# Smaller first input blocks, a rotation table sent in 32 rows and spread by lane exchange, and zeroed values moved to GpSimd

## The edit

The block tables: the table of angles leaves its block of 128 rows and goes in 32 rows (block r, 32 KB), and the partners' weights of the first layer leave the first blocks.

```diff
 PACKS = {
-    "a": (("x0", D), ("ident", 128)),
-    "b": (("ctx0", S), ("wk0", 2 * D)),
-    "c": (("rope0", 2 * 128), ("hmask", PER_ROW), ("pick", PER_ROW)),
-    "q": (("wq0", 2 * D),),
-    "d": (("x1", D), ("ctx1", S), ("identb", 64)),
-    "e": (("x2", D), ("x3", D), ("ctx2", S), ("ctx3", S), ("wv0", D)),
+    "a": (("x0", D), ("ident", 128), ("hmask", PER_ROW), ("pick", PER_ROW)),
+    "b": (("ctx0", S), ("wk0", D)),
+    "r": (("angles", 2 * 128),),
+    "q": (("wq0", D),),
+    "d": (("x1", D), ("ctx1", S), ("wk0_partner", D)),
+    "e": (("x2", D), ("x3", D), ("identb", 64)),
+    "v": (("ctx2", S), ("ctx3", S), ("wv0", D), ("wq0_partner", D)),
...
-            for p in "acdfgi":
+            for p in "ardefgi":
+                if p == "r":
+                    sp.wait_ge(angles_zeroed, 1)
+                    sp.dma_start(packs[p][0:128:APART, :], t[f"pack_{p}"]
+                                 ).then_inc(loaded[p], 16)
+                    continue
...
-            first_table(); second_queue("bqejh"); ...
+            first_table(); second_queue("bqvjh"); ...
```

```diff
-                for i in range(2):
+                for i in range(2 if j else 1):
...
+            def zero_angles():
+                dve.memset(angles, 0.0).then_inc(angles_zeroed, 1)
+            def spread_angles():
...
+                dve.stream_shuffle(rope0[:, :, :].rearrange("p a t -> p (a t)"), angles, SAME_ANGLE).then_inc(rope_ready, 1)
...
+                if j == 0:
+                    dve.tensor_tensor(ktmp[j][:, :, :], bank("k", j)[:, 0:128].unsqueeze(1).broadcast_to([128, 2, 128]),
+                                      rope[L], ALU.mult).then_inc(k_turning, 1)
+                    return
...
+            def partner_k():
...
+                dve.stream_shuffle(kbias[0][:, 0, :], ktmp[0][:, 1, :], PARTNER).then_inc(k_partner, 1)
...
+                    dve.tensor_tensor(K[L][:, 0, :], ktmp[j][:, 0, :], kbias[0][:, 0, :], ALU.subtract
+                                      ).then_inc(k_ready, 1)
...
-            zero_values(); norm_stats(0, 0); norm_moments(0, 0); normalise(0); rotate_k(0); rotated_k(0)
-            rotate_q(0); norm_stats(0, 1); rotated_q(0); norm_moments(0, 1); rotate_k(1); rotated_k(1)
+            zero_angles(); norm_stats(0, 0); norm_moments(0, 0); spread_angles(); normalise(0); rotate_k(0); partner_k(); rotated_k(0)
+            rotate_q(0); partner_q(); norm_stats(0, 1); rotated_q(0); norm_moments(0, 1); rotate_k(1); rotated_k(1)
```

```diff
+            def mask_half(u):
...
+                pool.tensor_tensor(K4[u][:, at, :], K[0][:, u, :].unsqueeze(1).broadcast_to([128, n, 128]),
+                                   hmask[:, at].unsqueeze(2).broadcast_to([128, n, 128]), ALU.mult
+                                   ).then_inc(k4_half, 1)
...
-            constants_small(); constants(0); constants(1); constants(2); constants(3); norm_eps(0, 0)
-            inverse_std(0, 0); constants(4); norm_eps(0, 1); ...
+            constants_small(); constants(0); constants(1); constants(2); norm_eps(0, 0)
+            inverse_std(0, 0); constants(3); constants(4); mask_half(0); norm_eps(0, 1); ...
...
-            inverse_std(0, 3); rotate_k1(3); mask_queries(2); mask_queries(3); constants(5); norm_eps(1, 0)
+            inverse_std(0, 3); constants(5); constants(6); rotate_k1(3); mask_queries(2); mask_queries(3); constants(7); norm_eps(1, 0)
...
-            keep_warm(9, "xn", 0); project_k(0); keep_warm(1, "xn", 0); turn_xn(0); keep_warm(2, "q", 0); project_q(0)
+            keep_warm(6, "xn", 0); project_k(0); keep_warm(2, "xn", 0); turn_xn(0); keep_warm(1, "q", 0); project_q(0)
```

More of the change, by code:

```diff
@@ L48 @@
 KEYS_ON_ACT = (0, 1)
+HALF_ON_ACT = PER_ROW // 2
+PARTNER = [lane ^ 1 for lane in range(32)]
+APART = 32 // DH
+SAME_ANGLE = [APART * (lane % DH) for lane in range(32)]
 B2_AFTER = 1
@@ L128, in build @@
         ctxT = [packed(f"ctx{s}") for s in range(B)]
-        wq, wk, wv = [split("wq0", 2), split("wq1", 2)], [split("wk0", 2), split("wk1", 2)], [packed("wv0"), packed("wv1")]
-        rope = [split("rope0", 2), split("rope1", 2)]
+        wv = [packed("wv0"), packed("wv1")]
+        wq = [[packed("wq0"), packed("wq0_partner")], [split("wq1", 2)[:, i, :] for i in range(2)]]
+        wk = [[packed("wk0"), packed("wk0_partner")], [split("wk1", 2)[:, i, :] for i in range(2)]]
+        angles = packed("angles")
+        rope0 = sb("rope0", [128, 2, 128])
+        rope = [rope0[:, :, :], split("rope1", 2)]
         ident, iota, hmask, picksmall, wg = (packed(name) for name in ("ident", "iota", "hmask", "pick", "wg"))
@@ L241, in build @@
         consts_set = sem("consts_set")
-        SPLIT_SET, LARGEST_SET, ZEROS_SET, ONES_SET, ALL_SET = 1, 2, 4, 5, 6
-        v_zeroed = sem("v_zeroed")
+        SPLIT_SET, LARGEST_SET, ZEROS_SET, ONES_SET, ALL_ZEROS_SET, ALL_SET = 1, 2, 4, 5, 7, 8
         pick_ready = sem("pick_ready")
@@ L270, in build @@
         k_ps = sem("k_ps")
+        angles_zeroed = sem("angles_zeroed")
+        rope_ready = sem("rope_ready")
+        k_partner = sem("k_partner")
+        q_partner = sem("q_partner")
+        k4_half = sem("k4_half")
         k_turning = sem("k_turning")
@@ L445, in constants @@
                 if i == 4:
-                    if unseen(pool, v_zeroed, 1):
-                        pool.wait_ge(v_zeroed, 1)
-                if i == 5:
                     if unseen(pool, consts_set, ZEROS_SET):
                         pool.wait_ge(consts_set, ZEROS_SET)
-                buffer, value = [(msplit[:, :, :].bitcast(F32), 0.0), (absmax[:, :, :], 1.0), (V[1][:, 0:2, :], 0.0), (V[1][:, 2:4, :], 0.0),
-                                 (per_head[0][:, :, :, DH], 1.0), (per_head[1][:, :, :, DH], 1.0)][i]
+                if i == 7:
+                    if unseen(pool, consts_set, ALL_ZEROS_SET):
+                        pool.wait_ge(consts_set, ALL_ZEROS_SET)
+                buffer, value = [(msplit[:, :, :].bitcast(F32), 0.0), (absmax[:, :, :], 1.0), (V[0][:, 0:2, :], 0.0), (V[0][:, 2:4, :], 0.0),
+                                 (per_head[0][:, :, :, DH], 1.0), (V[1][:, 0:2, :], 0.0), (V[1][:, 2:4, :], 0.0),
+                                 (per_head[1][:, :, :, DH], 1.0)][i]
                 pool.memset(buffer, value).then_inc(consts_set, 1)
             def spread_pick():
-                if unseen(pool, loaded["c"], 16):
-                    pool.wait_ge(loaded["c"], 16)
+                if unseen(pool, loaded["a"], 16):
+                    pool.wait_ge(loaded["a"], 16)
                 pool.tensor_copy(pick[:, :, :], picksmall.unsqueeze(2).broadcast_to([128, PER_ROW, 128])
@@ L487, in mask_keys @@
                                    ).then_inc(k4_ready, 1)
+            def mask_half(u):
+                if unseen(pool, loaded["a"], 16):
+                    pool.wait_ge(loaded["a"], 16)
+                if unseen(pool, k_ready, u + 1):
+                    pool.wait_ge(k_ready, u + 1)
+                at, n = slice(HALF_ON_ACT, PER_ROW), PER_ROW - HALF_ON_ACT
+                pool.tensor_tensor(K4[u][:, at, :], K[0][:, u, :].unsqueeze(1).broadcast_to([128, n, 128]),
+                                   hmask[:, at].unsqueeze(2).broadcast_to([128, n, 128]), ALU.mult
+                                   ).then_inc(k4_half, 1)
             def mask_queries(u):
-                if unseen(pool, loaded["c"], 16):
-                    pool.wait_ge(loaded["c"], 16)
+                if unseen(pool, loaded["a"], 16):
+                    pool.wait_ge(loaded["a"], 16)
                 if unseen(pool, q_ready, u + 1):
@@ L585, in biased @@
                 pool.tensor_tensor(xb[:, s, :], X[s], fb2[:, :], ALU.add).then_inc(f_xb, 1)
-            constants_small(); constants(0); constants(1); constants(2); constants(3); norm_eps(0, 0)
-            inverse_std(0, 0); constants(4); norm_eps(0, 1); inverse_std(0, 1); norm_eps(0, 2); inverse_std(0, 2)
+            constants_small(); constants(0); constants(1); constants(2); norm_eps(0, 0)
+            inverse_std(0, 0); constants(3); constants(4); mask_half(0); norm_eps(0, 1); inverse_std(0, 1); norm_eps(0, 2); inverse_std(0, 2)
             spread_pick(); mask_queries(0); mask_queries(1); mask_keys(2); norm_eps(0, 3); mask_keys(3)
-            inverse_std(0, 3); rotate_k1(3); mask_queries(2); mask_queries(3); constants(5); norm_eps(1, 0)
+            inverse_std(0, 3); constants(5); constants(6); rotate_k1(3); mask_queries(2); mask_queries(3); constants(7); norm_eps(1, 0)
             norm_eps(1, 1); inverse_std(1, 0); inverse_std(1, 1); ternary_round(0); gate_gap(0); gate_weights(0)
@@ L647, in project_k @@
                 if first + n > 2:
-                    if unseen(pe, loaded["e"], 16):
-                        pe.wait_ge(loaded["e"], 16)
+                    if unseen(pe, loaded["v"], 16):
+                        pe.wait_ge(loaded["v"], 16)
                 if L == 1:
@@ L654, in project_k @@
                         pe.wait_ge(used, times)
```

(79 more changed lines are left out.)

## The program it belongs to

```python
def _rope(x):
    ...
    cos, sin = (jnp.cos(ang), jnp.sin(ang))
    x1, x2 = (x[..., 0::2], x[..., 1::2])
    r1 = x1 * cos - x2 * sin
    r2 = x1 * sin + x2 * cos
    return jnp.stack([r1, r2], axis=-1).reshape(b, h, s, d)
...
q = jnp.einsum('bsd,de->bse', q, Wq)      # 16 heads of 8
k = jnp.einsum('bsd,de->bse', k, Wk)
v = jnp.einsum('bsd,de->bse', v, Wv)
qh, kh = (_rope(qh), _rope(kh))
score = jnp.einsum('bhqd,bhkd->bhqk', qh, kh) * scale
attn = jax.nn.softmax(score, axis=-1)
out = jnp.einsum('bhqk,bhkd->bhqd', attn, vh)
...
x = x + _L0_xattn_ref(_layernorm(x), ctx_1024, ctx_1024, Wq, Wk, Wv, Wo)
x = x + _L0_ffn_ref(_layernorm(x), ...)      # 8 experts, top 2
x = x + _L1_xattn_ref(_layernorm(x), ...)    # window of 64
x = x + _L1_ffn_ref(_layernorm(x), ...)      # ternary weights
```

## The kernel as it stood

| | before |
|---|---|
| median of 3 runs (range) | 111.4 us (110.76 to 111.78) |
| the profiled execution's own time | 110.94 us |
| its span on the slowest core | 108.8 us |
| spans of the 8 cores | 107.9 to 108.8 us |
| granted TensorE clock, mean of each core | 0.990 to 1.000 |
| PE busy | 98.2 us (90%) |
| DVE busy | 72.1 us (66%) |
| ACT busy | 60.1 us (55%) |
| POOL busy | 51.2 us (47%) |
| chain that ended last, by share | PE 49%, DVE 21%, issue 9%, POOL 9%, ACT 5%, DMA 4% |
| DMA packets | 2606, 5.49 MB |

### One profiled run, no edit

How to read it: one execution, slowest core, us unless ns; L and a number is a source line. 1 busy time by engine, 2 the same in 40 slices (tenths; PEclk the granted TensorE clock), 3 DMA queues, 4 the chain that set the end, 5 groups by cost and what they waited for, 6 DMA issues and landing times.

```text
span 108.8 us, 2897 instructions; the slowest of 8 cores (107.9 to 108.8 us)
## 1 busy us (share of the span) xinstructions
PE 98.2 (90%) x1092; PEld 69.2 (64%) x1092; DVE 72.1 (66%) x245; ACT 60.1 (55%) x149; POOL 51.2 (47%) x101
## 2 busy tenths in 40 slices
PE   6999794989999999999999999999799899888860
PEld 2365662575777999989999959594446457431540
DVE  5328998866751605459563779998957408998850
ACT  5041627282599492263665834280586577799950
POOL 8602867008440373959750749903997007190000
PEclk9999999999999999999999999999999999999999
DMA  3998999400000000000000000000000000000012
GB/s 76 178 280 275 322 320 298 109 3 6 0 0 0 6 6 0 0 0 6 0 0 0 0 6 0 3 0 0 6 0 6 0 6 0 3 0 0 0 30 73
DMA packets 2606, 5.49 MB, mean 50 GB/s; under 512 B 288, under 2 KB 1824, under 8 KB 2336
## 3 DMA queue, kind: packets, MB, share of 16 engines
q1 hardware_dynamic: 1872, 2.88, 9.5%
q10 hardware_dynamic: 720, 2.43, 7.5%
HBM read 5.04 MB, written 0.26 MB: 49 GB/s over the span
## 4 chain that ended last, share of the span: by engine, by line
PE 49%; DVE 21%; issue 9%; POOL 9%; ACT 5%; DMA 4%; DVEq 0%; POOLq 0%; ACTq 0%
PE PS L876 12%; PE PS L891 11%; DVE nmax L1242 6%; PE PS L725 4%; PE PS L787 4%; DMA pack_b<-in_pack_b 4%; PE PS L757 3%; POOL Qmasked L496 3%; PE PS L658 2%; ACT P L1051 2%; PE PS L675 2%; DVE absmax L1428 2%; DVE stats L1177 1%; POOL fw1q L543 1%; PE PS L862 1%
## 5 line engine op out<-in xcount | busy, mean ns | idle before, releaser
L1242 DVE TENSOR_REDUCE nmax<-PS 128x8 f32<-128x1024 f32 x16 | 19.1, 1217 | 3.9 <-PE PS L725 3.8
L1092 ACT ACTIVATE hid<-PS,pack_f 128x128 f32<-128x128 f32 (+1 forms) x48 | 16.5, 404 | 8.6 <-PE PS L876 8.4
L1051 ACT ACTIVATE P<-PS 128x1024 f32<-128x1024 f32 x16 | 15.9, 1029 | 5.4 <-PE PS L768 5.4
L876 PE MATMUL PS<-xgT,pack_g 128*128 128x128 f32 (+1 forms) x96 | 16.8, 312 | 0.0
L891 PE MATMUL PS<-pack_h,hid 128*128 128x128 f32 x128 | 16.7, 276 | 0.0
L464 POOL TENSOR_SCALAR var_eps<-moments 128x1 f32<-128x1 f32 x16 | 3.6, 227 | 27.4 <-DVE moments L1182 27.2
L891 PEld LDWEIGHTS PS<-pack_h,hid 128*128 128x128 f32 x128 | 15.6, 192 | 0.2
L876 PEld LDWEIGHTS PS<-xgT,pack_g 128*128 128x128 f32 x96 | 13.8, 191 | 0.8
L725 PE MATMUL PS<-Kmasked,Q 32*128 32x512 f32 x64 | 9.1, 639 | 1.9 <-DVE nmax L1242 1.5
L473 POOL TENSOR_TENSOR rstd<-var_eps,minus_half 128x1 f32<-128x1 f32 x16 | 9.0, 568 | 0.6
L757 PE MATMUL PS<-Qmasked,K 32*128 32x512 f32 x64 | 9.0, 633 | 0.1
(11 more groups left out here) (175 smaller groups left out, 192.9 us busy)
## 6 DMA issues: line engine op xcount, KB each, us to landing
pack_g<-in_pack_g SPq DMA_DIRECT2D x1, 1024.0 KB, 13.1
pack_h<-in_pack_h ACTq DMA_DIRECT2D x1, 1024.0 KB, 16.5
pack_j<-in_pack_j ACTq DMA_DIRECT2D x1, 706.5 KB, 12.6
pack_i<-in_pack_i SPq DMA_DIRECT2D x1, 512.0 KB, 16.6
pack_e<-in_pack_e ACTq DMA_DIRECT2D x1, 320.0 KB, 7.1
fb<-in_fb SPq DMA_DIRECT2D x1, 256.0 KB, 16.3
out_x<-yout SPq DMA_DIRECT2D x4, 64.0 KB, 2.2
pack_f<-in_pack_f SPq DMA_DIRECT2D x1, 212.0 KB, 7.1
```

What stands on the lines that cost most here:

```text
L876: mm = pe.matmul(bank("hid", g, e)[:, c * n * 128:(c + 1) * n * 128], w1[:, e, c * 128:(c + 1) * 128], xgT[g][:, :, :], start=True, stop=T ...
L1051: act.activation(P[u % 4][:, 8 * p:8 * p + 8, :], bank("turned", u, p).rearrange("p (h q) -> p h q", h=8), ACT.Exp).then_inc(exp_ready, 1)
L1092: act.activation(hid[expert(g, e) % HID_BUFFERS][:, c, 0:n, :], bank("hid", g, e)[:, c * n * 128:(c + 1) * n * 128].rearrange("p (b q) -> ...
L1242: dve.tensor_reduce(nmax[:, u, 8 * p:8 * p + 8], bank("max", u, p).rearrange("p (h k) -> p h k", h=8), AX.X, ALU.max, negate=True).then_in ...
```

## Measured

New time over old: 1.032, so slower.

The kernel became slower: 115.1 us median (114.97 to 115.44, 5 runs) against 111.4 us before (110.76 to 111.78, 5 runs), a ratio of 1.032 with a 95% interval of 1.0266 to 1.0373. The profiled execution took 114.97 us.

A forecast was written before the change was run, and what follows sets the result against it. It took data arrival and one TensorE and VectorE chain to the first queries to bound the first 9 us, with shifts reaching the end nearly whole. Savings of 1.75 minus 0.78 us gave 0.97 us: 110.5 us, range 109.7 to 111.4 us.

The forecast's parts named there:

- the zeroing of the second layer's values on GpSimd: The later memset on GpSimd was said to fall into 6.47 us of idleness there and was counted as nothing.
- its strongest rival: At the start, TensorE's clock rises later and early stages lose more than gained: 112.2 us; slower by over 1% got 0.11.
- the moved constant multiplications: One more ahead of the turn of the normalised rows, less one behind it: perhaps 0.3 us added at the slow clock.
- The expected gain of 1 us: In the first 9 us, up to the first queries: 1.75 us taken off minus 0.78 us added, 0.97 us.
- Block b lands 0.7 us sooner: Ahead of the first keys' projection, block b falls from 192 to 128 KB: 3.3 us in place of 3.98 us.
- The wait for block q goes: The 0.48 us wait ahead of the queries' weights should go; counted as 0.1 us gained.
- Halving the projections and adding lane exchanges: First projections halve, saving 0.6 us for keys and 0.35 us for queries; a 128x128 lane exchange adds 0.28 us.

## Afterwards

### Why the prediction was wrong

It forecast 110.5 us (109.7 to 111.4); the kernel took 115.1 us, against 111.4 us before.

**The main cause is the zeroing of the second layer's values on GpSimd in the middle of the first layer.** This is the step that failed first: the prediction counted this zeroing as nothing, because GpSimd stood idle there for 6.47 us. It asked whether GpSimd had time, not whom its memset would meet. Two memsets of 1.9 us together run beside VectorE's normalisation of the last unit, and that takes 1.81 us in place of 0.35 us on every core. The split of the maxima behind it is late, TensorE stands idle for 1.06 us ahead of the product that needs it, and on four of the eight cores the granted clock near there goes to half for 3.4 to 6.8 us. Why the other four keep it, with the same instruction blocked, no run shows. With those memsets held back by some 0.6 us, until that work is done, and nothing else changed, the instruction took 0.35 us, no core lost its clock, and the kernel took 112.46 us, 1.4% above before in place of 3.2%. With only that placement put into the kernel before, it took 113.46 us, 2.3% above before.

The Trainium skill bears on it, "SBUF — State Buffer", section "Who interferes with whom": VectorE in a mode that uses both of its ports and GpSimd contend for one pair of ports, and the one that comes second is blocked for the whole instruction of the other. The trace agrees in the main, though it does not show the mode: with those memsets put into the kernel before, the VectorE instruction began 0.16 us after them and ended 0.08 us after their end. That it was blocked through two memsets in a row, and not through one, is what the trace adds. Reductions from PSUM beside the same memsets kept their 2.36 us for two.

**The second cause is TensorE's slow rate at the start**, which the prediction named as its strongest rival, at 112.2 us, and gave a small chance. That was right in kind and too small in weight. A second step failed here, the one that priced the moved constant multiplications at 0.3 us: they were counted as work on the path, and not for the rate of TensorE that they keep up. With six in place of nine ahead of the first projection TensorE has done less when the first data comes, and then stands idle between the small pieces behind it: in the changed kernel it was busy 1.97 us of the 2.5 us from 5.5 us on, before 2.49 us, with the halved projections giving it less to do there too. On its slowest core it ran at half rate until past 12 us, so that the first scores took 2.09 us in place of 1.14 us. With only these numbers put into the kernel before, it took 113.11 us, 2.2% above before: in the profiled execution one core of eight ended at 110.9 us while the middle core stayed at 108.2 us, and in the other three the middle core too was 1 to 2 us slower than before. Inside the changed kernel the start weighs less than the memsets. Put back alone there, the old numbers gave 113.67 us, 2.7% above before in place of 3.2%; beside the memsets held back they gave 112.07 us in place of 112.46 us. Both gains are within the uncertainty of the times, and only the traces show the half rate gone on all 8 cores. With both faults undone, the kernel's 112.07 us is 1.0% above before (interval 0.2% to 1.9%). The single effects, 2.3% and 2.2% in the kernel before, add up to more than the whole of 3.2%; which cores they strike changes from execution to execution, and the time is that of the slowest one, whichever fault made it slow.

On the clock the Trainium skill says, in "TensorE: Matmul & The Clock Gate", Part 1, that a gate lets half or all of the pulses through according to how busy the engine has been lately. The trace agrees: the granted clock near 20 us is 0.50 or 1.00, and on the slowest core it falls at 23.0 us, where TensorE had been busy 1.66 us of the three from 20 us on; in the kernel before it was busy 2.89 us in the same stretch, and the clock stayed. At the start the granted clock of that core reads 1.00 while the durations show half rate until past 12 us (two 512-column multiplications take 1.06 us, at full rate 0.59 us), so the start is read from durations.

**The expected gain of 1 us**, point by point:
- *Block b lands 0.7 us sooner.* It did better, and the first projection began 1.41 us earlier. But the first keys ended at 6.56 us, where the eight cores of before had them between 6.4 and 7.1 us: the projection of two instructions took 0.80 us at half rate, the angles' spread, for which the sum had no term, held VectorE from 4.75 to 5.19 us, and the normalisation behind it took 0.79 us beside another memset on GpSimd.
- *The wait for block q goes.* On the slowest core it went; on another core q, with half the bytes, took 5.9 us and TensorE waited 1.07 us for it.
- *The second unit's block was not in the sum.* Block d, with 192 KB in place of 160 KB, landed at 8.6 us in place of 7.2 us, and the first queries' addition waited for it behind the second unit's statistics: they ended at 9.09 us against 8.98 us. With d one place earlier in the queue it landed 2.7 us sooner after its issue, for only 32 KB less ahead, so arrivals can't be reckoned from bytes as the prediction did for block b. The kernel did not gain by that order (113.05 us, against 112.46 us with the same memsets held back and the old place of d); block b took 3.6 us to land in place of 2.6 us.
- *Halving the projections and adding lane exchanges.* The sizes of the exchanges were right (0.29 and 0.30 us for 128x128, forecast 0.28 us); the projections saved less than half, at the slow rate: 0.80 us for the keys in place of 1.22 us, and 0.77 us for the queries, no less than the 0.70 us before.

The remaining 1.0% with both faults undone is not explained: the middle core is as fast as before (108.0 us against 108.2 us), and on the slowest core the end behind the last computation is 3.8 us in place of 2.1 us, with one output store that took 3.4 us to land.

### What to carry to other kernels

An idle engine is no free place: ask what the moved instruction will run beside, and put a GpSimd memset next to VectorE reductions that read PSUM, not next to a normalisation from SBUF to SBUF like this one. Multiplications that only keep TensorE busy are not padding: bring the first data sooner and they must still fill the time until the rate is up, and every wait behind that. With eight cores the worst one is the time, so look at the clock and span of all of them, and in every execution: in the one that was profiled, the median core hid the fault of the start altogether.

### What the runs showed of the hardware

- A VectorE normalisation (TENSOR_SCALAR, 128x128 f32, SBUF to SBUF, 0.35 us alone) stood for 1.81 us beside two GpSimd memsets of 128x1056 (1.9 us together), on all 8 cores; reductions of 128x1024 from PSUM beside the same memsets were not slowed (2.36 us for two, both ways).
- The same program gave, in one execution, cores at full rate for their first projection (0.71 us for four instructions) and cores at half rate (1.22 us), with waits of 1.78 and 1.62 us ahead of it. The kernel before has both kinds too (0.61 to 1.23 us), but there the first scores start at 9.4 us at the latest, and here at up to 11.6 us.
- DMA delivery had a lull that did not follow the bytes: 47 to 132 GB/s over the 8 cores between 3.0 and 5.5 us with the smaller blocks, 166 to 215 GB/s in the same stretch before, and 248 to 323 GB/s in the 2.5 us behind it. With the block of 192 KB ahead of that of 32 KB the lull was gone (185 to 247 GB/s). Over the 8 cores the block of 32 KB took 2.9 to 4.1 us from issue to landing, that of 64 KB 3.4 to 5.9 us and that of 128 KB 2.2 to 2.8 us. Whether the place of the small block makes the lull, or its form of 32 separate rows, was not tried.
